# A graph attention layer: the Mish product in two halves, with the next group's clamp between them

## The chip, the cores and the metric

The kernel runs on one core of a Trainium2 chip. The metric is the device time of one execution, in microseconds; the executions of the kernel before took 2433.11 to 2437.27 us, with a median of 2434.49 us over three.

## The reference

One layer of graph attention over 12500 nodes of 256 features and 200000 edges, sorted by their receiving node, then a residual sum and a layer norm. There are 8 heads of 32 features.

```python
def mish(x):
    return x * jnp.tanh(jax.nn.softplus(x))
sent = jnp.einsum('ed,dhk->ehk', nodes[senders], Wi) + bi
recv = jnp.einsum('ed,dhk->ehk', nodes[receivers], Wj) + bj
x = mish(sent + recv)
logits = jnp.einsum('ehk,k->eh', x, a_w) + a_b
maxs = jax.ops.segment_max(logits, receivers, num_segments=n)
unnorm = jnp.exp(logits - maxs[receivers])
denom = jax.ops.segment_sum(unnorm, receivers, num_segments=n)
weights = unnorm / denom[receivers]
messages = sent * weights[:, :, None]
out = jax.ops.segment_sum(messages, receivers, num_segments=n)
...
x = _layernorm(x + out, axis=-1)
```

## The kernel before

A first stage (some 250 us) multiplies all nodes by the two weight matrices and writes the rows back to memory. Then comes the stage of this case. The edges are cut into 107 windows of 1872 edges; a window is held as 15 tiles of 128 edges (TILES), and the tiles are dealt out to 4 groups (GROUPS) of 4, 4, 4 and 3 tiles. Every engine runs the same double loop in its own program: over windows i, and in each over four slots g = 0 to 3. In a slot each engine does one group's share of every pipeline stage, and `behind(i, g, lag)` names the group that a stage works on, `lag` slots back. The order inside a slot is written by hand and is the same in every window; the engines meet only through counting semaphores.

What one group passes through:

1. POOL gathers the senders' rows with indirect DMAs, one for each tile (L658), 15 in a window, six slots ahead. A buffer comes free when PE has done its last sum with it (out_done).
2. PE builds z, the sum of sent and received features, turned so that features lie on partitions: transposes of the gathered rows (L889) and matmuls with the receivers' rows (L892). z_ps has two buffers (par = g % 2), each of two halves hf of 128 features by 4 x 128 edges, one PSUM bank each.
3. Mish is z times (1 - 2 / ((1 + e^z)^2 + 1)). ScalarE takes the first exponential of z (L744); VectorE cuts it at 1e9, the clamp (L1139, on e_buf in place); ScalarE squares 1 + e (L780) and takes the logarithm (L789), and at the start of the next slot the second exponential, of minus the logarithm (L739). VectorE forms the product (e - 0.5) * z (L1112), which reads e_buf and z_ps and writes h_buf; the factor that is missing lies in the score weights.
4. PE reduces h_buf to the scores of the heads (L904), one slot later. h_done frees z_ps for PE's next z in this buffer (two groups on) and starts the scores.
5. Per window, VectorE scans the scores (L1160, L1161, L1177, L1212) to find each segment's maximum, with a carry from PE (L932, L933); PE spreads the segment marks (L941) and turns the difference (L943); ScalarE takes the weights' exponentials (L768, L769).
6. VectorE multiplies rows by weights (L1120, `messages`), PE sums them into the nodes (L951), and VectorE and ScalarE do the layer norm in small steps (L1081, L1086 and others, `refine_a` to `refine_d`).

VectorE also builds the selection tiles (L1171), which PE turns (L925) and ScalarE copies (L750).

ScalarE's slot: second exponential of the last group (L739), first exponential of this group (L744), copy (L750), small steps of some slots, square (L780), logarithm (L789). VectorE's slot: product of the last group (L1112), in slot 0 two Newton steps (L1081, L1086), clamp of this group (L1139), and then everything else. PE's slot: z (L889, L892), scores of two groups back (L904), turnings (L925), the per-window steps of some slots, sums (L951).

Of the kernel before, what the change touches and what calls it, by code (L numbers as in the profile page):

```python
# [8 lines left out]
ALU = mybir.AluOpType  # L9
# [7 lines left out]
GROUPS = 4  # L17
# [10 lines left out]
E_MAX = 1.0e9  # L28
# [52 lines left out]
def behind(i, g, lag):  # L81

    s = g - lag
    return i.shift(s // GROUPS), s % GROUPS


def width(g):

    return len(range(g, TILES, GROUPS))


def gnn_program(nc, x, src, dst, wi, bi, wj, bj, aw, ab, out):
# [22 lines left out]
    with ctx:  # L115
        def sb(name, shape, dt=F32):
            return ctx.enter_context(nc.sbuf_tensor(name, shape, dt))

        def sem(name):
            return ctx.enter_context(nc.semaphore(name))  # L120
# [43 lines left out]
        e_buf = sb("e_buf", [P, 2, 2, WIDE * P])  # L164
        h_buf = sb("h_buf", [P, 2, 2, WIDE * P])
# [71 lines left out]
        z_ps = ctx.enter_context(nc.psum_tensor("z_ps", [P, 2, 2, WIDE * P], F32))  # L237
# [64 lines left out]
        exp_done = sem("exp_done")  # L302
        cut_done = sem("cut_done")
# [3 lines left out]
        h_done = sem("h_done")  # L307
# [522 lines left out]
        def _(pe):  # L830
# [41 lines left out]
            def blocks_path():  # L872

                def slot(i, g):

                    par = g % 2

                    if i.exists:
                        k, n = i.buf, width(g)
                        pe.wait_ge(selT_done, i.count(GROUPS, g + 1))  # L880
                        if g == 0:
                            pe.wait_ge(r_in[k], i.uses(16))
                        pe.wait_ge(gathered[k][g], i.uses(16 * n))
                        if i.positive(GROUPS, g - 1):
                            pe.wait_ge(h_done, i.count(GROUPS, g - 1))
                        for hf in range(2):
                            f = slice(hf * P, (hf + 1) * P)
                            for t in range(n):
                                pe.matmul(z_ps[:, par, hf, t * P:(t + 1) * P], s_buf[:, k, g + GROUPS * t, f],  # L889
                                          ident[:, :], is_transpose=True, start=t == 0, stop=False)  # L890
                            for part in range(2):
                                last = pe.matmul(z_ps[:, par, hf, 0:n * P], r_buf[:, k, part, f], selT[:, par, 0:n * P],  # L892
                                                 start=False, stop=part == 1)
                        last.then_inc(z_done, 1)

                    j, h = behind(i, g, 2)
                    if j.exists:
                        pe.wait_ge(h_done, j.count(GROUPS, h + 1))
                        if h == 0:
                            pe.wait_ge(lt_done, j.count(1, 4))  # L900
                        for hf in range(2):
                            for t in range(width(h)):
                                at_end = h == max(v for v in range(GROUPS) if t < width(v))
                                last = pe.matmul(lt_ps[32 * t:32 * t + 32, :], score_w[:, h, hf, :],  # L904
                                                 h_buf[:, par, hf, t * P:(t + 1) * P],
                                                 start=h == 0 and hf == 0, stop=at_end and hf == 1,
                                                 tile_position=(0, 32 * t))
                        last.then_inc(score_done, 1)

                    m = i.shift(3)  # L910
                    if g == 1 and m.exists:
                        pe.wait_ge(rows_in[m.half], m.half_uses(48))
                        if m.positive(1):
                            pe.wait_ge(lt_done, m.count(1))
                        pe.sem_inc(pe_passed, 1)
                        pe.transpose(tcol_ps, rows[:, m.half, :],
                                     ident[0:2 * TILES + 1, 0:2 * TILES + 1]).then_inc(rows_turned, 1)

                    j, h = behind(i, g, -2)
                    if j.exists:  # L920
                        pe.wait_ge(sel_done, j.count(GROUPS, h + 1))
                        if j.positive(GROUPS, h):
                            pe.wait_ge(selT_done, j.count(GROUPS, h))
                        for t in range(width(h)):
                            last = pe.transpose(selT_ps[:, t * P:(t + 1) * P], sel[:, j.buf, h + GROUPS * t, :],  # L925
                                                ident[:, :])
                        last.then_inc(selT_tr, 1)

                    b = i.shift(-1)
                    if g == 3 and b.exists:  # L930
                        pe.wait_ge(scan_done, b.count(1, 1))
                        pe.matmul(carry_ps[:, 0:1], from_before[:, :], fwd[:, P - 1:P], start=True, stop=True)  # L932
                        pe.matmul(carry_ps[:, 1:2], from_after[:, :], bwd[:, 0:1], start=True,  # L933
                                  stop=True).then_inc(carry_done, 1)
                    b, a = i.shift(-2), i.shift(-1)
                    if g == 0 and b.exists:
                        pe.wait_ge(diff_done, b.count(1, 1))
                    if g == 0 and a.exists:
                        pe.wait_ge(steps_in[a.half], a.half_uses(32))
                        pe.sem_inc(pe_passed, 1)  # L940
                        pe.matmul(pen_ps, rep[:, :], steps[:, a.half, :], start=True, stop=True).then_inc(pen_done, 1)  # L941
                    if g == 0 and b.exists:
                        pe.transpose(turned_ps, diff[:, :], ident[:, :]).then_inc(turned_done, 1)  # L943

                    j, h = behind(i, g, 10)
                    if j.exists:
                        pe.wait_ge(msg_done, j.count(GROUPS, h + 1))
                        if h == 0 and j.positive(1):
                            pe.wait_ge(acc_read, j.count(1))
                        for t in range(h, TILES, GROUPS):  # L950
                            last = pe.matmul(acc_ps, sel[:, j.buf, t, :], s_buf[:, j.buf, t, :],  # L951
                                             start=t == 0, stop=h == GROUPS - 1 and t + GROUPS >= TILES)
                        last.then_inc(out_done, 1)

                def body(i):
                    for g in range(GROUPS):
                        slot(i, g)

                iterations(pe, body, first=-3, last=windows + 4)
# [24 lines left out]
        def _(dve):  # L984
# [98 lines left out]
            def refine_b(before):  # L1083

                dve.wait_ge(newton, before * 4 + 1)
                dve.tensor_tensor(nt[:, 1:2], nt[:, 0:1], rs0[:, :], ALU.mult).then_inc(newton, 1)  # L1086
# [16 lines left out]

            def blocks_path():

                def mish(j, h, par):

                    w = width(h) * P
                    if j.positive(GROUPS, h - 1):
                        dve.wait_ge(score_done, j.count(GROUPS, h - 1))  # L1110
                    dve.wait_ge(r_done, j.count(GROUPS, h + 1))
                    dve.scalar_tensor_tensor(h_buf[:, par, :, 0:w], e_buf[:, par, :, 0:w], 0.5, z_ps[:, par, :, 0:w],  # L1112
                                             ALU.subtract, ALU.mult).then_inc(h_done, 1)

                def messages(j, h):
# [7 lines left out]
                def slot(i, g):  # L1123

                    par, cols = g % 2, width(g) * P
                    before, third, fourth, coming = i.shift(-1), i.shift(-3), i.shift(-4), i.shift(3)

                    j, h = behind(i, g, 1)
                    if j.exists:
                        mish(j, h, 1 - par)  # L1130

                    if g == 0 and fourth.exists:
                        refine_a(fourth.count(1))
                    if g == 0 and fourth.exists:
                        refine_b(fourth.count(1))

                    if i.exists:
                        dve.wait_ge(exp_done, i.count(GROUPS, g + 1))
                        dve.tensor_scalar(e_buf[:, par, :, 0:cols], e_buf[:, par, :, 0:cols], E_MAX, None,  # L1139
                                          ALU.min).then_inc(cut_done, 1)  # L1140

                    if g == 1 and third.exists:
                        dve.wait_ge(out_done, third.count(GROUPS, GROUPS))
# [10 lines left out]
                    j, h = behind(i, g, 8)  # L1154
# [9 lines left out]
                    j, h = behind(i, g, -4)  # L1164
# [23 lines left out]
                    j, h = behind(i, g, 8)  # L1188
# [31 lines left out]
                def body(i):  # L1220
                    for g in range(GROUPS):
                        slot(i, g)
# [158 lines left out]
```

## Time and profile before

| | us | share of the span |
|---|---|---|
| median of three executions | 2434.49 | |
| the profiled execution | 2435.07 | |
| its span | 2433.3 | |
| PE busy (matmuls) | 2318.4 | 95% |
| VectorE busy | 2107.7 | 87% |
| ScalarE busy | 2029.1 | 83% |
| POOL busy | 1717.2 | 71% |

The shares are means over the projection stage, the ramps and the steady windows. The ends of matmuls are modelled, so that a busy PE is not necessarily a full one; the starts are what was recorded. An operation of VectorE or ScalarE is shown until its end, and the next one of the same engine may start up to 0.1 us before it.

### The profile page before, as it was taken

The numbers are of one execution on the slowest core, as the hardware profiler recorded it, in microseconds if no ns is written. First come the engines' busy times: TensorE is split into PE (matmuls) and PEld (weight loads), VectorE is DVE, ScalarE is ACT, GpSimd is POOL, SyncE is SP. The second block draws the span as 40 slices with busy tenths as digits, with TensorE's granted clock in tenths as the row PEclk, the third lists the DMA queues.
The fourth block names the chain that finished last, engine by engine and source line by source line (L and its number), as shares of the span: only waits on it lengthen the run. The fifth ranks groups of instructions, "written<-read, shape, count | busy, mean of one in ns | idle before, by whom it ended". The sixth has DMA issues, their size and how long they took to land.

```text
span 2433.3 us, 59390 instructions
## 1 busy us (share of the span) xinstructions
PE 2318.4 (95%) x17807; PEld 1753.9 (72%) x17807; DVE 2107.7 (87%) x5175; ACT 2029.1 (83%) x2980; POOL 1717.2 (71%) x1829
## 2 busy tenths in 40 slices
PE   3997799999999999999999999999999999999997
PEld 2775577777777777777777777777777777777775
DVE  4776589988899989998999888889998999899987
ACT  1333899999999999999999999999999999999994
POOL 3555777777777777777777777777777777777770
PEclk8998899999999999999999999999999999999999
DMA  6787444444444444444444444444444444444440
GB/s 188 271 290 247 131 128 130 130 129 128 128 127 125 123 126 125 125 122 126 124 125 123 126 124 124 124 125 125 124 124 125 126 124 124 125 126 124 135 119 20
DMA packets 167463, 329.27 MB, mean 135 GB/s; under 512 B 46332, under 2 KB 92002, under 8 KB 167379
## 3 DMA queue, kind: packets, MB, share of 16 engines
q0 software_dynamic: 90208, 252.28, 34.8%
q1 hardware_dynamic: 77202, 76.35, 10.7%
q8 instruction: 26, 0.43, 0.1%
q14 instruction: 27, 0.21, 0.0%
HBM read 273.42 MB, written 56.64 MB: 136 GB/s over the span
## 4 chain that ended last, share of the span: by engine, by line
ACT 42%; DVE 29%; issue 19%; PE 6%; DMA 2%; DVEq 1%; POOL 1%; POOLq 0%; SPq 0%; ACTq 0%
ACT e_buf L780 14%; ACT e_buf L789 14%; ACT e_buf L739 14%; DVE e_buf L1139 11%; DVE h_buf L1112 4%; DVE s_buf L1120 4%; PE z_ps L849 3%; DVE sel L1171 2%; DVE fwd L1177 2%; DVE top L1212 2%; DMA received_rows<-rhl 1%; PE pm L951 1%; DVE nt L1081 1%; DVE dl L1208 1%; DMA xt<-in_x_dram 1%
## 5 line engine op out<-in xcount | busy, mean ns | idle before, releaser
L658 POOL DMA_INDIRECT s_buf<-sent_rows,src_i x1605 | 1597.5, 995 | 548.9 <-issue 500.1
L951 PE MATMUL pm<-s_buf,sel 128*128 128x264 f32 x3210 | 795.1, 390 | 2.1 <-DVE y L1182 2.1
L1112 DVE SCALAR_TENSOR_TENSOR h_buf<-e_buf,z_ps 128x1024 f32<-128x1024 f32 (+1 forms) x428 | 494.1, 1155 | 224.1 <-ACT e_buf L739 217.3
L951 PEld LDWEIGHTS pm<-s_buf,sel 128*128 128x128 f32 x3210 | 583.8, 192 | 80.3 <-issue 3.1
L892 PE MATMUL z_ps<-selT,r_buf 128*128 128x512 f32 (+1 forms) x1712 | 586.4, 424 | 0.0
L780 ACT ACTIVATE e_buf<-e_buf 128x1024 f32<-128x1024 f32 (+1 forms) x428 | 430.7, 1006 | 180.2 <-DVE e_buf L1139 180.2
L889 PE MATMUL z_ps<-ident,s_buf 128*128 128x128 f32 x3210 | 500.7, 276 | 37.5 <-DVE h_buf L1112 17.4
L889 PEld LDWEIGHTS z_ps<-ident,s_buf 128*128 128x128 f32 x3210 | 386.4, 141 | 194.8 <-ACT selT L750 75.3
L1120 DVE TENSOR_TENSOR s_buf<-s_buf,pm 128x1024 f32<-128x1024 f32 (+1 forms) x428 | 486.8, 1137 | 0.2 <-ACT s_buf L769 0.2
L739 ACT ACTIVATE e_buf<-e_buf 128x1024 f32<-128x1024 f32 (+1 forms) x428 | 429.8, 1004 | 13.6
L789 ACT ACTIVATE e_buf<-e_buf 128x1024 f32<-128x1024 f32 (+1 forms) x428 | 430.6, 1006 | 10.3
L744 ACT ACTIVATE e_buf<-z_ps 128x1024 f32<-128x1024 f32 (+1 forms) x428 | 407.9, 953 | 4.5 <-PE z_ps L892 4.5
L1171 DVE TENSOR_SCALAR sel<-node_col,dl 128x128 f32<-128x128 f32 x1605 | 356.6, 295 | 0.0
L1139 DVE TENSOR_SCALAR e_buf<-e_buf 128x1024 f32<-128x1024 f32 (+1 forms) x428 | 283.8, 663 | 7.8 <-ACT e_buf L744 7.8
L904 PE MATMUL pm<-h_buf,score_w 128*32 128x128 f32 x6420 | 275.5, 279 | 0.0
L925 PE MATMUL pm<-ident,sel 128*128 128x128 f32 x1605 | 270.3, 288 | 0.8 <-ACT selT L750 0.8
L904 PEld LDWEIGHTS pm<-h_buf,score_w 128*32 128x32 f32 x6420 | 160.4, 109 | 143.8 <-issue 143.4
L892 PEld LDWEIGHTS z_ps<-selT,r_buf 128*128 128x128 f32 x1712 | 260.6, 192 | 0.0
L750 ACT ACTIVATE selT<-pm 128x512 fp32r<-128x512 f32 (+1 forms) x428 | 240.8, 563 | 2.2 <-PE pm L925 2.1
L925 PEld LDWEIGHTS pm<-ident,sel 128*128 128x128 f32 x1605 | 168.4, 141 | 69.4 <-issue 63.7
L849 PE MATMUL z_ps<-w_part,xT_part 128*128 128x512 f32 x588 | 165.8, 420 | 17.7 <-DVE xT_part L1050 17.5
L849 PEld LDWEIGHTS z_ps<-w_part,xT_part 128*128 128x128 f32 x588 | 106.5, 195 | 43.6 <-DVE xT_part L1050 22.1
(108 smaller groups left out, 1510.0 us busy)
## 6 DMA issues: line engine op xcount, KB each, us to landing
r_buf<-received_rows SPq DMA_DIRECT2D x107, 256.0 KB, 2.8
s_buf<-sent_rows,src_i POOLq DMA_INDIRECT x1605
received_rows<-rhl POOLq DMA_DIRECT2D x98, 256.0 KB, 3.3
x_buf<-in_x_dram SPq DMA_DIRECT2D x106, 128.0 KB, 2.1
out_dram<-y_buf SPq DMA_DIRECT2D x106, 128.0 KB
sent_rows<-sr POOLq DMA_DIRECT2D x98, 128.0 KB, 3.1
xt<-in_x_dram SPq DMA_DIRECT2D x97, 128.0 KB, 3.5
sel<-dst_padded POOLq DMA_DIRECT2D x3, 781.5 KB, 6.0
```

The source lines that it names most:

```text
L658: pool.indirect_dma_start(out=s_buf[:, k, t, 0:D], out_offset=None, in_=s_dram, in_offset=bass.IndirectOffsetOnAxis(ap=src_i[:, k, t:t + 1 ...
L739: act.activation(e_buf[:, 1 - par, :, 0:w], e_buf[:, 1 - par, :, 0:w], ACT.Exp, scale=-1.0).then_inc(r_done, 1)
L780: act.activation(e_buf[:, par, :, 0:cols], e_buf[:, par, :, 0:cols], ACT.Square, bias=1.0).then_inc(sq_done, 1)
L789: act.activation(e_buf[:, par, :, 0:cols], e_buf[:, par, :, 0:cols], ACT.Ln, bias=1.0).then_inc(ln_done, 1)
L889: pe.matmul(z_ps[:, par, hf, t * P:(t + 1) * P], s_buf[:, k, g + GROUPS * t, f], ident[:, :], is_transpose=True, start=t == 0, stop=False)
L892: last = pe.matmul(z_ps[:, par, hf, 0:n * P], r_buf[:, k, part, f], selT[:, par, 0:n * P], start=False, stop=part == 1)
L904: last = pe.matmul(lt_ps[32 * t:32 * t + 32, :], score_w[:, h, hf, :], h_buf[:, par, hf, t * P:(t + 1) * P], start=h == 0 and hf == 0, sto ...
L925: last = pe.transpose(selT_ps[:, t * P:(t + 1) * P], sel[:, j.buf, h + GROUPS * t, :], ident[:, :])
L951: last = pe.matmul(acc_ps, sel[:, j.buf, t, :], s_buf[:, j.buf, t, :], start=t == 0, stop=h == GROUPS - 1 and t + GROUPS >= TILES)
L1112: dve.scalar_tensor_tensor(h_buf[:, par, :, 0:w], e_buf[:, par, :, 0:w], 0.5, z_ps[:, par, :, 0:w], ALU.subtract, ALU.mult).then_inc(h_don ...
L1120: dve.tensor_tensor(sent, sent, weights[:, :, :, None].broadcast_to([P, width(h), HEADS, HD]), ALU.mult).then_inc(msg_done, 1)
L1139: dve.tensor_scalar(e_buf[:, par, :, 0:cols], e_buf[:, par, :, 0:cols], E_MAX, None, ALU.min).then_inc(cut_done, 1)
```

## The change

The product L1112 was one instruction over both halves hf of a group. Now `mish` takes hf and works on one half, 128 x 512 elements (384 for the group of three tiles), and counts h_done up once for each, so that every count of h_done is made twice as large. VectorE's slot becomes: half 0 of the last group's product, clamp of this group, half 1 of the product, the two Newton steps, then the rest as before. The wait for score_done (h_buf is free) stands ahead of half 0 only. PE waits for each half of h_done ahead of the transposes into the same half of z_ps, where it waited once for both; its scores wait for both halves, as before. The second exponential (L739) stays one instruction over both halves.

```diff
@@ -881,9 +881,9 @@
                         pe.wait_ge(gathered[k][g], i.uses(16 * n))
-                        if i.positive(GROUPS, g - 1):
-                            pe.wait_ge(h_done, i.count(GROUPS, g - 1))
                         for hf in range(2):
+                            if i.positive(2 * GROUPS, 2 * (g - 2) + hf + 1):
+                                pe.wait_ge(h_done, i.count(2 * GROUPS, 2 * (g - 2) + hf + 1))
                             f = slice(hf * P, (hf + 1) * P)
...
@@ -895,7 +895,7 @@
-                        pe.wait_ge(h_done, j.count(GROUPS, h + 1))
+                        pe.wait_ge(h_done, j.count(2 * GROUPS, 2 * h + 2))
...
@@ -1103,13 +1103,13 @@
-                def mish(j, h, par):
+                def mish(j, h, par, hf):
 
                     w = width(h) * P
-                    if j.positive(GROUPS, h - 1):
+                    if hf == 0 and j.positive(GROUPS, h - 1):
                         dve.wait_ge(score_done, j.count(GROUPS, h - 1))
                     dve.wait_ge(r_done, j.count(GROUPS, h + 1))
-                    dve.scalar_tensor_tensor(h_buf[:, par, :, 0:w], e_buf[:, par, :, 0:w], 0.5, z_ps[:, par, :, 0:w],
+                    dve.scalar_tensor_tensor(h_buf[:, par, hf, 0:w], e_buf[:, par, hf, 0:w], 0.5, z_ps[:, par, hf, 0:w],
                                              ALU.subtract, ALU.mult).then_inc(h_done, 1)
...
@@ -1127,17 +1127,21 @@
                     if j.exists:
-                        mish(j, h, 1 - par)
+                        mish(j, h, 1 - par, 0)
+
+                    if i.exists:
+                        dve.wait_ge(exp_done, i.count(GROUPS, g + 1))
+                        dve.tensor_scalar(e_buf[:, par, :, 0:cols], e_buf[:, par, :, 0:cols], E_MAX, None,
+                                          ALU.min).then_inc(cut_done, 1)
+
+                    j, h = behind(i, g, 1)
+                    if j.exists:
+                        mish(j, h, 1 - par, 1)
 
                     if g == 0 and fourth.exists:
                         refine_a(fourth.count(1))
                     if g == 0 and fourth.exists:
                         refine_b(fourth.count(1))
-
-                    if i.exists:
-                        dve.wait_ge(exp_done, i.count(GROUPS, g + 1))
-                        dve.tensor_scalar(e_buf[:, par, :, 0:cols], e_buf[:, par, :, 0:cols], E_MAX, None,
-                                          ALU.min).then_inc(cut_done, 1)
```

## Rows read from the trace of the kernel before

**Rows 1.** The page, part 4: the chain that ended last, by engine.

```profile
ACT 42%; DVE 29%; issue 19%; PE 6%; DMA 2%; DVEq 1%; POOL 1%; POOLq 0%; SPq 0%; ACTq 0%
```

**Rows 2.** Steady stretch: busy us of PE, PEld, DVE, ACT, POOL; then clock.

```profile
1000.00:1400.00 400.00, 394.25 (x3161) 298.12 (x3160) 360.48 (x893) 362.02 (x516) 296.19 (x299) 1.00 0.43 125
```

**Rows 3.** Groups by shape, 600:2200: xcount, busy us, mean ns, idle before.

```profile
L658 POOL DMA_INDIRECT s_buf<-sent_rows,src_i x1193 | 1188.8, 996 | 411.6 <-issue 380.8 <-PE pm L951 30.9
...
L1112 DVE SCALAR_TENSOR_TENSOR h_buf<-e_buf,z_ps 128x1024 f32<-128x1024 f32 x239 | 291.9, 1221 | 144.9 <-ACT e_buf L739 143.9 <-PE pm L904 1.0
...
L1112 DVE SCALAR_TENSOR_TENSOR h_buf<-e_buf,z_ps 128x768 f32<-128x768 f32 x79 | 75.4, 955 | 7.5 <-ACT e_buf L739 5.0
```

**Rows 4.** Timeline, one slot: start us, us, engine, line, out<-in, [idle before <-releaser].

```profile
1162.20 1.06 ACT L739 ACTIVATE e_buf<-e_buf 128x1024 f32<-128x1024 f32 x1
...
1163.16 1.01 ACT L744 ACTIVATE e_buf<-z_ps 128x1024 f32<-128x1024 f32 x1
1163.36 1.22 DVE L1112 SCALAR_TENSOR_TENSOR h_buf<-e_buf,z_ps 128x1024 f32<-128x1024 f32 x1 [0.31 <-ACT e_buf L739]
...
1164.17 1.13 POOL L658 DMA_INDIRECT s_buf<-sent_rows,src_i  x1 [0.30 <-issue]
1164.50 0.69 DVE L1139 TENSOR_SCALAR e_buf<-e_buf 128x1024 f32<-128x1024 f32 x1
...
1165.22 1.06 ACT L780 ACTIVATE e_buf<-e_buf 128x1024 f32<-128x1024 f32 x1 [0.56 <-DVE e_buf L1139]
```

**Rows 5.** Timeline, the three slots that follow: L744, L1139, L780.

```profile
1168.36 0.79 ACT L744 ACTIVATE e_buf<-z_ps 128x768 f32<-128x768 f32 x1
...
1169.70 0.55 DVE L1139 TENSOR_SCALAR e_buf<-e_buf 128x768 f32<-128x768 f32 x1
...
1170.29 0.84 ACT L780 ACTIVATE e_buf<-e_buf 128x768 f32<-128x768 f32 x1 [0.47 <-DVE e_buf L1139]
...
1172.80 1.01 ACT L744 ACTIVATE e_buf<-z_ps 128x1024 f32<-128x1024 f32 x1
...
1174.93 1.06 ACT L780 ACTIVATE e_buf<-e_buf 128x1024 f32<-128x1024 f32 x1 [0.29 <-DVE e_buf L1139]
...
1178.08 1.01 ACT L744 ACTIVATE e_buf<-z_ps 128x1024 f32<-128x1024 f32 x1
...
1180.13 1.06 ACT L780 ACTIVATE e_buf<-e_buf 128x1024 f32<-128x1024 f32 x1 [0.32 <-DVE e_buf L1139]
```

**Rows 6.** Groups by shape, VectorE, 100 to 300 us: 512 elements from z_ps.

```profile
L1065 DVE TENSOR_TENSOR sr<-z_ps,bias 128x512 f32<-128x512 f32 x72 | 49.7, 691 | 12.0 <-PE z_ps L849 9.8
```

**Rows 7.** Timeline, PE in the same window: sums, z, turnings, followers.

```profile
1162.27 0.66 PE L925 MATMUL pm<-ident,sel 128*128 128x128 f32 x4
...
1162.76 1.95 PE L951 MATMUL pm<-s_buf,sel 128*128 128x264 f32 x8
...
1164.73 0.52 PE L889 MATMUL z_ps<-ident,s_buf 128*128 128x128 f32 x3
...
1166.79 0.66 PE L925 MATMUL pm<-ident,sel 128*128 128x128 f32 x4
...
1167.34 0.38 PE L932 MATMUL pm<-fwd,from_before 128*128 128x1 f32 x2
...
1167.81 2.03 PE L951 MATMUL pm<-s_buf,sel 128*128 128x264 f32 x8
...
1169.93 0.63 PE L889 MATMUL z_ps<-ident,s_buf 128*128 128x128 f32 x4
...
1172.42 0.65 PE L925 MATMUL pm<-ident,sel 128*128 128x128 f32 x4
...
1173.10 0.46 PE L941 MATMUL pm<-steps,rep 15*128 15x129 f32 x2
...
1173.65 1.95 PE L951 MATMUL pm<-s_buf,sel 128*128 128x264 f32 x8
...
1175.43 0.60 PE L889 MATMUL z_ps<-ident,s_buf 128*128 128x128 f32 x4
```

## The prediction

> **What bounds the kernel now.** I read the page first, for the busy shares and the chain that ended last; then the busy time of a steady stretch, to see whether the shares hold there; then the groups of instructions with their waits; last the timeline of one window, because no share tells which wait ends last. The chain runs mostly through ACT (42%) and DVE (29%) and hardly through PE (6%) [rows 1]. Yet in the steady stretch PE is busy 394.25 us of 400, DVE 360, ACT 362, at a granted clock of 1.00 [rows 2]. POOL issues 15 gathers in a window, and 1193 of them lie in 1600 us [rows 3]: 79.5 windows, 20.12 us each. Nearly the whole span is this one window, repeated 107 times with a ramp at each end; I count 105.
>
> A window has four slots, and the handover in each is the same [rows 4]. ScalarE ends the second exponential of the last group (L739) at 1162.20 + 1.06 = 1163.26. Call that the zero of the slot. VectorE starts the product (L1112) at +0.10 and takes 1.22; the clamp (L1139) starts at +1.24 and takes 0.69; ScalarE's square (L780) starts at +1.96, 0.03 behind the clamp. ScalarE has by then sat idle for 0.56 us. Its first exponential of the new group (L744) was over at 1163.16 + 1.01 = +0.91. So the clamp could have started 0.33 us earlier, but stood behind a product that nobody on ScalarE waits for. In this window ScalarE waits for the clamp 0.56, 0.47, 0.29 and 0.32 us [rows 4, 5]. VectorE for its part waits for L739 144.9 + 7.5 us in 79.5 windows, 1.92 us a window [rows 3]. The two engines wait for each other by turns, and PE runs alongside, nearly full.
>
> **What the change does, part by part.** *The price of a half.* 1024 elements take 1221 ns and 768 take 955 [rows 3]: 1.04 ns an element and 157 ns fixed. A half of 512 is 157 + 532 = 0.69 us, one of 384 is 0.56. The nearest row of an operation of 512 elements that also reads z_ps is L1065 at 691 ns [rows 6], which agrees. In the queue the next instruction starts 0.08 before the end of the product (1164.50 against 1164.58) [rows 4], so a half occupies 0.61 and two 1.22 against 1.14: about +0.08 a slot, 0.3 us a window. From below, it costs nothing if the fixed part is all hidden; from above, the whole 157 ns, 0.63 a window. I take 0.3. The profile shows this fixed part; "Perfetto Trace Analysis" of the Trainium skill, section "Optimizing Scalar/DVE Operations", has some 125 ns per VectorE instruction on PSUM and advises grouping where the engine is saturated. By its figure the split would be an estimated 0.5 us a window, within those bounds; the advice speaks against this change, and the section also allows breaking up instructions where other engines starve.
>
> *The clamp comes earlier.* Half 0 of the product runs from +0.10 to about +0.71 in the queue. The clamp then waits for L744 (+0.91), starts some 0.04 later and takes 0.69, and the square can start 0.03 after it: L744's end + 0.76 for four tiles, + 0.62 for three. Slot by slot, with the times of L744 and L780 [rows 4, 5]: 1164.17 + 0.76 = 1164.93 against 1165.22, 0.29 gained; 1169.15 + 0.62 = 1169.77, but ScalarE is itself busy to 1170.29 - 0.47 = 1169.82, 0.47 gained; 1173.81 + 0.76 = 1174.57, ScalarE busy to 1174.64, 0.29 gained; 1179.09 + 0.76 = 1179.85 against 1180.13, 0.28 gained. Sum 1.33 us a window. In the slot of group 0 the two small Newton steps (L1081, L1086) also leave the path ahead of the clamp; that is in the 0.29, since ScalarE then has its own work there.
>
> *Half 1 and all behind it come later.* Half 1 starts at about +1.56 and ends at +2.24, where the whole product ended at +1.32. VectorE's other work (scans, selections, messages, statistics) thus starts about 0.3 later in the slot than before. Cover for that is the 1.92 us a window in which VectorE waits for L739: its own work is 20.12 - 1.92 = 18.2, with the split 18.5, and up to 0.9 of new waiting between half 0 and the clamp (0.95 - 0.71 = 0.24 in two slots, none ahead of the three-tile clamp, 0.38 behind the three-tile product). That is at most 19.4.
>
> *PE's waits.* PE's transposes of the next group wait for half 0 only, and the second half of them for half 1. Queued behind that wait are the scores, the turning of the selections and the sums. In the slot shown, PE could start at 1162.76 + 1.78, that is +1.28. It reaches the second half of a three-tile group less than half of the way to L925 later (1166.79 - 1164.73 = 2.06, scores included) [rows 7], at +2.0 to +2.3, while half 1 is ready at about +2.3: a stall of up to 0.3 if PE runs early, none if PE is the late one. SP issues loads on z_done, pen_done and yx_done, with a window or more of lead; POOL gathers when PE has freed a buffer. Neither queue gets a new wait. The extra waits in PE's and VectorE's queues themselves I cost at nothing: they are dispatched while a matmul or clamp runs.
>
> *What is late next: PE.* Its busy share hides gaps, since the ends of matmuls are modelled, so I compare starts of like groups [rows 7]. Eight sums (L951) to the next z (L889) take 1175.43 - 1173.65 = 1.78 us at the quickest; 1.97 from 1162.76, so 0.19 idle; 2.12 from 1167.81, of which 0.08 is in the sums themselves (2.03 against 1.95), so 0.26 idle. Four turnings (L925) to what follows take 0.49 at the quickest (1162.27 to 1162.76), 0.55 ahead of L932 and 0.68 ahead of L941: 0.06 and 0.19 idle. The fourth slot has six sums and nothing to compare; I count no gap in it. PE thus idles 0.70 us a window, where it waits for products, scans and differences of VectorE, and its own work is 19.42.
>
> *POOL.* 411.6 us idle over 1193 gathers is 0.345 each, of which 0.30 precedes every gather [rows 3, 4]; the rest is 0.67 a window, so POOL's own work is 19.45. It runs up to six slots ahead of its use, and so may fall a little behind each window before anyone waits.
>
> **The sum.** Floors of a window: ScalarE 20.12 - 1.33 = 18.8, VectorE 18.5 to 19.4, PE 19.42, POOL 19.45. Three queues lie within 0.1 us, so I don't take PE's whole 0.70 but 0.62: 19.50 a window. 105 x 0.62 = 65 us. The profiled execution took 2435.07 us (its span 2433.3), 0.6 above the median of the three runs, 2434.49. 2435 - 65 = 2370. All of PE's idle time gives 2435 - 73 = 2362.
>
> **The rivals.** *ScalarE alone sets the end* (PE's gaps are not its floor): 105 x 1.33 = 140 us, 2295. Against: PE's starts. 0.03.
> *VectorE gets late*: it reaches half 0 after L739 is done, and only part of the clamp's lead is left. Its work behind the clamp moves by 0.3 to 0.4 a slot, and in the slot shown its present wait is 0.31 [rows 4]. Then about 0.3 a window remains: 2404. 0.15.
> *POOL's gathers get longer.* One takes 996 ns in the mean, but 1.13 us where the clamp starts beside it [rows 3, 4]. If denser VectorE work adds 0.3 a window, POOL holds 19.75 and the gain is 0.37: 2396. 0.08. The Trainium skill ("SBUF — State Buffer", section "SBUF: two separate sides") says that the port pair shared by VectorE and GpSimd is locked for a whole instruction; the stretched gather agrees, and by that rule this is the rival.
> *PE waits for VectorE's late products (slower).* L932 waits for the scans, with 0.06 of idle, L941 for the difference, with 0.19. If both come 0.45 later and z's gaps (0.45 together) close, PE's window is 20.12 + 0.90 - 0.45 = 20.57, and 47 us are lost: 2482. It decides from the point at which the delay exceeds what PE itself is late. For: these two waits are the tightest in the kernel. Against: VectorE has 1.92 of slack a window to catch up. 0.09.
> *The change doesn't do what it says*: half 0 and the clamp start so late that the square comes no earlier: 2435. It takes a VectorE that is always late, against its 1.92. 0.05.
>
> **The numbers.** The forecast has 0.60, with its own range 2358 to 2385. The range 2350 to 2410 takes in the late VectorE and POOL rivals and the two prices of a half (0 or 0.63 a window, some 30 us if VectorE were the bound); it leaves out 0.17. Faster by over 0.2% 0.86, within 0.2% 0.05, slower 0.09; 0.2% is about what a measurement of this kernel can tell from no change.
>
> **What would show it.** L1112 as 856 instructions of about 0.69 and 0.56 us; ScalarE's waits for the clamp down from 1.64 us a window to under 0.9; a window of 19.5 us; PE's gaps ahead of z gone; the gap between half 0 and the clamp about 0.2. I am wrong if halves take over 0.8 us, if PE stands before L932 or L941 for over 0.3, or if VectorE no longer waits at all ahead of half 0 and the window stays at 20.

## The result, and the profile after

The changed kernel takes 2419.54 us (2418.57 to 2421.85, five runs) against 2434.5: a ratio of 0.9938 with a 95% interval of 0.9924 to 0.9953. That is faster by 15 us, where 65 were forecast, and above the range of 2350 to 2410. The profiled execution has a span of 2416.8.

The chain of the page (part 4) now runs through PE, where it ran through ScalarE and VectorE [rows 1]:

```profile
PE 63%; DVE 13%; issue 11%; ACT 6%; POOL 3%; DMA 3%; DVEq 0%; SPq 0%; POOLq 0%; ACTq 0%
...
L1112 DVE SCALAR_TENSOR_TENSOR h_buf<-e_buf,z_ps 128x512 f32<-128x512 f32 (+1 forms) x856 | 549.9, 642 | 113.7 <-issue 72.2
...
L780 ACT ACTIVATE e_buf<-e_buf 128x1024 f32<-128x1024 f32 (+1 forms) x428 | 431.2, 1007 | 110.0 <-DVE e_buf L1134 109.2
```

The page of the kernel before has this for the square:

```profile
L780 ACT ACTIVATE e_buf<-e_buf 128x1024 f32<-128x1024 f32 (+1 forms) x428 | 430.7, 1006 | 180.2 <-DVE e_buf L1139 180.2
```

So the step meant to happen did: ScalarE's wait for the clamp over the whole span fell to 110 us from 180, and PE leads. In the groups by shape of the steady stretch from 600 to 2200 us, the halves cost what was reckoned, and one of them stands out:

```profile
L658 POOL DMA_INDIRECT s_buf<-sent_rows,src_i x1198 | 1183.3, 988 | 418.0 <-issue 360.9 <-PE pm L951 57.1
...
L1112 DVE SCALAR_TENSOR_TENSOR h_buf<-e_buf,z_ps 128x512 f32<-128x512 f32 x475 | 320.3, 674 | 17.3 <-ACT e_buf L739 17.3
...
L1112 DVE SCALAR_TENSOR_TENSOR h_buf<-e_buf,z_ps 128x384 f32<-128x384 f32 x160 | 87.5, 547 | 65.6 <-issue 65.6
```

A half takes 674 and 547 ns (reckoned: 0.69 and 0.56). But the half of the three-tile group has an idle time of 65.6 us before it, in 20 places, put down to "issue": nothing that the profile can name. Before, the product's idle time was put down to L739 [rows 3]. Its place is always the same. First VectorE around such a place in the kernel before, then in the changed one (timelines; columns as in rows 4):

```profile
1212.84 0.29 DVE L1218 TENSOR_TENSOR diff<-logit,top 128x128 f32<-128x128 f32 x1
1213.39 0.95 DVE L1112 SCALAR_TENSOR_TENSOR h_buf<-e_buf,z_ps 128x768 f32<-128x768 f32 x1 [0.25 <-ACT e_buf L739]
```

```profile
881.89 0.29 DVE L1222 TENSOR_TENSOR diff<-logit,top 128x128 f32<-128x128 f32 x1
...
885.35 0.55 DVE L1112 SCALAR_TENSOR_TENSOR h_buf<-e_buf,z_ps 128x384 f32<-128x384 f32 x1 [3.17 <-issue]
885.82 0.68 DVE L1134 TENSOR_SCALAR e_buf<-e_buf 128x1024 f32<-128x1024 f32 x1
885.96 0.42 PEld L889 LDWEIGHTS z_ps<-ident,s_buf 128*128 128x128 f32 x4 [1.43 <-DVE h_buf L1112]
885.96 0.66 PE L889 MATMUL z_ps<-ident,s_buf 128*128 128x128 f32 x4 [1.01 <-DVE h_buf L1112]
...
886.54 1.06 ACT L780 ACTIVATE e_buf<-e_buf 128x1024 f32<-128x1024 f32 x1 [2.90 <-DVE e_buf L1134]
```

This is the end of a turn of VectorE's loop, which holds four windows and is run 23 times. Before, the product follows 0.55 us after the start of the last operation of the turn; now 3.46. PE stands for 1.01 us and ScalarE for 2.90. The windows of one turn, cut at the layer norm's logarithm on ScalarE (busy us of PE, PEld, DVE, ACT and POOL, then clock and DMA), show that what is wrong with the changed kernel is there:

```profile
840.01:859.32 19.31, 19.31 (x161) 15.23 (x160) 18.43 (x50) 18.43 (x27) 14.26 (x16) 1.00 0.44 128
859.32:878.63 19.31, 19.31 (x161) 15.24 (x160) 18.37 (x50) 18.43 (x27) 14.74 (x16) 1.00 0.46 131
878.63:901.12 22.49, 20.58 (x161) 14.86 (x160) 18.36 (x50) 18.44 (x28) 15.67 (x16) 1.00 0.40 119
901.12:920.49 19.37, 19.37 (x161) 15.24 (x160) 18.44 (x50) 18.42 (x27) 14.47 (x15) 1.00 0.43 125
```

Three windows take 19.3 to 19.4 us, less than the 19.50 of the forecast; the one with the turn takes 22.49. Over all turns the means are 19.37, 19.33, 19.32 and 22.57, against 20.11, 20.12, 20.07 and 20.37 before. The DMA queues of the steady stretch, 600 to 2200 us, name the matter. Before there are two rows and no other, after there is a third:

```profile
q0 software_dynamic: 57270, 156.46, 33.7%
q1 hardware_dynamic: 44054, 43.58, 9.4%
```

```profile
q0 software_dynamic: 57451, 156.95, 34.2%
q1 hardware_dynamic: 43766, 43.32, 9.4%
q14 instruction: 99, 0.81, 0.2%
```

99 packets of 8 KB fetch instructions in a stretch where the kernel before fetched none, five in each turn. Three of the five follow the branch back: those of one turn start at 883.3, 886.0 and 888.7 us, the branch is at 882.0, and VectorE's next instruction issues at 885.16. Counted in all of VectorE's records (one for each instruction), from branch to branch, a turn has 287 where it had 271. The waits that are instructions of their own number 36 in both, so the 16 more are the halves. The two later fetches of a turn fall near its records 138 and 262 to 264, some 125 apart.

### The profile page after: what moved, and what is told of

Same layout as the page of the kernel before. It is cut to its first block, busy times and chain, and to the rows that moved or that the text cites. A ratio compares the mean times of both kernels' runs of the same rounds, so it can differ in the third digit from the quotient of the medians.

```text
span 2416.8 us, 60439 instructions
## 1 busy us (share of the span) xinstructions
PE 2286.3 (95%) x17807; PEld 1759.6 (73%) x17807; DVE 2137.6 (88%) x5603; ACT 2047.2 (85%) x2980; POOL 1703.5 (70%) x1829
## 4 chain that ended last, share of the span: by engine, by line
PE 63%; DVE 13%; issue 11%; ACT 6%; POOL 3%; DMA 3%; DVEq 0%; SPq 0%; POOLq 0%; ACTq 0%
PE pm L951 21%; PE z_ps L892 10%; PE z_ps L889 10%; PE pm L904 7%; PE pm L925 7%; DVE h_buf L1112 3%; POOL s_buf L658 3%; PE z_ps L849 3%; ACT e_buf L789 2%; ACT e_buf L780 2%; DVE e_buf L1134 2%; DVE sel L1175 2%; PE pm L941 1%; DMA received_rows<-rhl 1%; ACT e_buf L739 1%
## 5 line engine op out<-in xcount | busy, mean ns | idle before, releaser
L1112 DVE SCALAR_TENSOR_TENSOR h_buf<-e_buf,z_ps 128x512 f32<-128x512 f32 (+1 forms) x856 | 549.9, 642 | 113.7 <-issue 72.2
L889 PEld LDWEIGHTS z_ps<-ident,s_buf 128*128 128x128 f32 x3210 | 394.5, 141 | 187.1 <-DVE h_buf L1112 88.2
L780 ACT ACTIVATE e_buf<-e_buf 128x1024 f32<-128x1024 f32 (+1 forms) x428 | 431.2, 1007 | 110.0 <-DVE e_buf L1134 109.2
L739 ACT ACTIVATE e_buf<-e_buf 128x1024 f32<-128x1024 f32 (+1 forms) x428 | 430.2, 1005 | 13.6
L744 ACT ACTIVATE e_buf<-z_ps 128x1024 f32<-128x1024 f32 (+1 forms) x428 | 409.0, 956 | 6.4 <-PE z_ps L892 4.6
L925 PEld LDWEIGHTS pm<-ident,sel 128*128 128x128 f32 x1605 | 168.5, 141 | 69.5 <-issue 64.0
```

The source lines that it names most:

```text
L739: act.activation(e_buf[:, 1 - par, :, 0:w], e_buf[:, 1 - par, :, 0:w], ACT.Exp, scale=-1.0).then_inc(r_done, 1)
L744: act.activation(e_buf[:, par, :, 0:cols], z_ps[:, par, :, 0:cols], ACT.Exp).then_inc(exp_done, 1)
L780: act.activation(e_buf[:, par, :, 0:cols], e_buf[:, par, :, 0:cols], ACT.Square, bias=1.0).then_inc(sq_done, 1)
L1112: dve.scalar_tensor_tensor(h_buf[:, par, hf, 0:w], e_buf[:, par, hf, 0:w], 0.5, z_ps[:, par, hf, 0:w], ALU.subtract, ALU.mult).then_inc(h_ ...
```

## The experiments

The theory after this first look: VectorE's instruction memory holds the loop of the kernel before, whole, and not that of the changed one, because of where the longer loop lies. From the fetches I reckoned blocks of 128 instructions. The loop of the changed kernel starts some 119 into a block and touches four; the one before has 31 fewer records ahead of it, so it starts at some 88 and touches three. The rivals: the loop is too long wherever it lies; or the pause isn't what costs the time.

**The place of the loop.** In the kernels that follow, memsets of one element are put at the head of VectorE's program, where it waits for its first input. Lines after the new ones have higher numbers: by 1 on PE and ScalarE, by 3 on VectorE.

```diff
         eps_sb = sb("eps_sb", [P, 1])
+        pad_sb = sb("pad_sb", [1, 256])
...
             dve.memset(eps_sb[:, :], EPS).then_inc(s_dve_const, 1)
+            for n in range(48):
+                dve.memset(pad_sb[:, n:n + 1], 0.0)
```

> The changed kernel, with 48 VectorE memsets of one element each at the head of VectorE's program, where it waits for its first input. Nothing in the loop differs; only the place of the loop in VectorE's program is later by 48 instructions. Theory 'place': the 3.2 us that VectorE loses at each of the 23 turns of its loop (and the five instruction fetches of 8 KB in a turn) come from the loop's code lying across four fetch blocks; moved by 48 it lies in three, the fetches and the pause vanish, the window of each turn that takes 22.57 us falls to about 19.6, and the time is 2419.5 - 23 x 2.9 = about 2353 (2345 to 2362). Rival 'length': 287 instructions in a loop are too many wherever they lie (271 were not): 2420 to 2423, pauses unchanged. Rival 'the pause only shows where engines queue': time unchanged although the fetches vanish.

Measured: 2350.01 us (2348.87 to 2351.12), a ratio of 0.9653 to the kernel before, interval 0.964 to 0.9666. The pause is gone, and so are the fetches (one packet of queue q14 in the stretch, where there were 99). I call this kernel the padded change from here on. The windows of a turn, and the page's chain:

```profile
842.29:861.64 19.35, 19.35 (x161) 15.23 (x160) 18.55 (x50) 18.43 (x27) 14.78 (x16) 1.00 0.44 131
861.64:881.13 19.49, 19.49 (x161) 15.25 (x160) 18.82 (x50) 18.46 (x28) 14.92 (x16) 1.00 0.43 128
881.13:900.49 19.36, 19.36 (x161) 15.24 (x160) 18.57 (x50) 18.45 (x28) 14.79 (x16) 1.00 0.46 130
900.49:919.82 19.33, 19.33 (x160) 15.22 (x160) 18.54 (x50) 18.43 (x27) 14.76 (x16) 1.00 0.44 130
```

```profile
PE 90%; DMA 2%; DVE 2%; issue 2%; ACT 2%; POOL 1%; SPq 0%; POOLq 0%; DVEq 0%; ACTq 0%
PE pm L952 30%; PE z_ps L893 15%; PE z_ps L890 15%; PE pm L905 10%; PE pm L926 10%; PE z_ps L850 3%; PE pm L942 2%; PE pm L944 1%; PE pm L933 1%; DMA received_rows<-rhl 1%; PE pm L934 1%; PE pm L917 1%; DMA xt<-in_x_dram 1%; PE z_ps L859 1%
```

48 instructions more, none of which does anything, make the changed kernel 69.5 us faster. The rivals fall. The same for the kernel before, moved to where the loop would cross (30 instead of 48):

> The kernel before, with 30 such memsets at the head of VectorE's program: the same loop of 271 instructions, moved to nearly the place it has in the changed kernel (it starts one instruction earlier). Theory 'place': it now crosses a fetch block more too, VectorE pauses 3.2 us at each of 23 turns, of which some 1 us is taken up by its slack: 2434.5 + 23 x 2.2 = about 2485 (2470 to 2505). Rival 'length': 271 instructions still fit, 2434 to 2438.

Measured: 2502.53 us, ratio 1.0279 (1.0265 to 1.0293). VectorE at one of its turns, and the queues of the stretch:

```profile
904.67 0.29 DVE L1221 TENSOR_TENSOR diff<-logit,top 128x128 f32<-128x128 f32 x1
908.56 0.95 DVE L1115 SCALAR_TENSOR_TENSOR h_buf<-e_buf,z_ps 128x768 f32<-128x768 f32 x1 [3.59 <-issue]
```

```profile
q14 instruction: 95, 0.78, 0.1%
```

A loop of 271 instructions pauses too, so length isn't the matter. The loss is 68 us, 3.1 a turn (23.50 against 20.37). I had expected 2485, with some 1 us of each pause caught up; nothing of it is. Three further places of the changed kernel's loop tell how far the edge is known:

> As with 48, but 112 memsets: by the trace of the changed kernel a fetch falls on instructions 9, 137 and 265 of the loop, so blocks are 128 long and the loop has to begin at most 97 instructions into one; with 112 more it begins 103 in. Theory 'place', with blocks of 128: the pauses are back, 2418 to 2428. If blocks were longer, or any shift of this size cured it: 2345 to 2362, as with 48.

Measured: 2411.79 us (2410.68 to 2416.34), pauses of 2.9 to 3.5 us. Outside again, as reckoned, but below the range of 2418 to 2428: 8 us under the unpadded kernel, 0.3 us a turn (22.27 in the window against 22.57). The traces show what differs. By the reckoning, the unpadded loop enters its second block at its 10th record, this one at its 26th. VectorE right behind the pause, in the unpadded change and then with 112 memsets:

```profile
886.88 0.15 DVE L1081 SCALAR_TENSOR_TENSOR nt<-mv,rs 128x1 f32<-128x1 f32 x1
887.74 0.16 DVE L1086 TENSOR_TENSOR nt<-nt,rs 128x1 f32<-128x1 f32 x1 [0.71 <-DVE nt L1081]
```

```profile
882.30 0.15 DVE L1084 SCALAR_TENSOR_TENSOR nt<-mv,rs 128x1 f32<-128x1 f32 x1
882.49 0.16 DVE L1089 TENSOR_TENSOR nt<-nt,rs 128x1 f32<-128x1 f32 x1
```

In the unpadded change the 10th record (L1086) starts 0.66 us later behind the branch, in the mean of 20 turns, than in the padded one: a second pause, just where the reckoning puts the edge of a block. The kernel before, moved by 30, starts at 118 and should enter its second block at its 11th record; there it is the 11th (L1094) that starts late, by 1.03 us. With 112 memsets nothing is late there. So the traces give the edge to one instruction. That this second pause makes up the 0.3 us a turn is my reading and is not tested.

> The change with 100 memsets ahead. By the reckoning from the fetches (blocks of 128 instructions, loop of 287 free of pauses where it begins at most 97 instructions into a block; unpadded 119, so with 100 more 91) it lies just inside: no pause, 2349 to 2358. With 112 it was outside, 2411.8. If the edge lay elsewhere than reckoned, about 2412 to 2420.

Measured: 2353.75 us. Inside.

> The change with 176 memsets, 128 more than the 48 that cured it. Theory 'the place within a block of 128 decides': no pause, about 2350 to 2360 (the 128 further memsets may cost up to some us at the start). If the place within 256 decided, so that 48 and 176 differ: pauses, 2412 to 2425.

Measured: 2352.99 us. Seven places in all agree. With a loop of 287, starts at 39, 91 and again 39 (one block further) are free, 103 and 119 pause; with one of 271, 88 is free and 118 pauses. All follow one rule: a loop that touches at most three blocks of 128 runs without fetches, and one that touches a fourth is fetched again at each turn. "Runtime: NRT & Kernel Launch" of the Trainium skill, section "Instruction fetch mechanics", says that a taken branch whose target is no longer held stalls for a fetch, which these traces confirm (3 us). It gives 512 instructions in pages of 256. Two pages of 256 don't fit these runs: a loop of 287 would then pause only at the last 30 of 256 starts, and the unpadded kernel and the one with 112, whose starts are 112 apart, could not both pause. The measurement decides, for blocks of 128. The total of 512, which would be four of them, is not contradicted by these runs.

**What each part of the change is worth,** with the pause out of the way. Split alone:

```diff
                         mish(j, h, 1 - par, 0)
+                        mish(j, h, 1 - par, 1)
+
+                    if g == 0 and fourth.exists:
+                        refine_a(fourth.count(1))
+                    if g == 0 and fourth.exists:
+                        refine_b(fourth.count(1))
 
                     if i.exists:
...
-                    j, h = behind(i, g, 1)
-                    if j.exists:
-                        mish(j, h, 1 - par, 1)
-
-                    if g == 0 and fourth.exists:
-                        refine_a(fourth.count(1))
-                    if g == 0 and fourth.exists:
-                        refine_b(fourth.count(1))
```

> Split alone: the two halves of the product back to back and the clamp behind them, as in the kernel before; PE's waits by halves as in the change; 48 memsets ahead, so that no pause is expected. This prices a half. Theory: a half occupies VectorE 0.6 us, the clamp comes some 0.07 us later in each slot, a window grows from 20.12 to 20.2 to 20.4 us: 2440 to 2468. Rival 'PE's finer waits are what gained': under 2430.

Measured: 2460.58 us, ratio 1.0115 (1.0098 to 1.0132), a window of 20.42. Against 20.17 before, the split costs 0.25 us a window. The waits of the stretch (who <- for whom: total us, times, longest us) show the two engines by turns, as before, and one more:

```profile
ACT e_buf L781 <- DVE e_buf L1143: 151.7, 311, 0.6
DVE h_buf L1115 <- ACT e_buf L740: 151.1, 255, 1.0
...
PEld pm L933 <- DVE bwd L1165: 54.1, 79, 0.8
```

PE waits 54.1 us for the scans, where it waited 1.1 in the kernel before. The slower rival's mechanism is real when the clamp is not brought forward: VectorE's later work does reach PE. So the 0.25 is what the split costs in this kernel, and not VectorE's own extra time alone.

The clamp brought forward and the product left whole:

```diff
+                    if i.exists:
+                        dve.wait_ge(exp_done, i.count(GROUPS, g + 1))
+                        dve.tensor_scalar(e_buf[:, par, :, 0:cols], e_buf[:, par, :, 0:cols], E_MAX, None,
+                                          ALU.min).then_inc(cut_done, 1)
+
                     j, h = behind(i, g, 1)
                     if j.exists:
                         mish(j, h, 1 - par)
...
-                    if i.exists:
-                        dve.wait_ge(exp_done, i.count(GROUPS, g + 1))
-                        dve.tensor_scalar(e_buf[:, par, :, 0:cols], e_buf[:, par, :, 0:cols], E_MAX, None,
-                                          ALU.min).then_inc(cut_done, 1)
```

> The kernel before with the clamp ahead of the whole product, which stays one instruction; loop of 271 instructions at its old place, no pause expected. By the theory of the two engines' handover, ScalarE gets its clamp as early as in the change (or earlier), but z_ps, h_buf and all behind the product come 0.6 to 1.2 us later, so that PE waits: a window of 20.0 to 20.5 us, 2425 to 2470. Rival 'only the clamp's place matters, halves are needless': a window of 19.4, 2350 to 2370.

Measured: 2454.27 us, ratio 1.0086 (1.007 to 1.0102), a window of 20.31. Its waits:

```profile
DVE e_buf L1130 <- ACT e_buf L744: 156.7, 237, 1.1
PEld z_ps L889 <- issue: 112.5, 158, 1.1
...
ACT e_buf L744 <- PE z_ps L892: 60.4, 79, 0.8
...
PE z_ps L889 <- DVE h_buf L1112: 40.7, 80, 0.7
```

VectorE stands 156.7 us, 0.66 in each of 237 slots, ahead of a clamp that can't start yet, and then the product comes late for PE. Half 0 is what fills that hole. POOL's gathers are longer here too:

```profile
L658 POOL DMA_INDIRECT s_buf<-sent_rows,src_i x1185 | 1239.7, 1046 | 361.1 <-issue 337.1 <-PE pm L951 24.1
```

One takes 1046 ns in the mean (996 before [rows 3]), 1315 where it lies beside the clamp for over 0.2 us and 946 where it doesn't touch it, and the gap ahead of each is 0.305, the least there is. So POOL has next to nothing to spare in a window of 20.31 either; whether its longer gathers hold the kernel up, no run here tests.

PE waiting once for both halves:

```diff
+                        if i.positive(2 * GROUPS, 2 * (g - 2) + 2):
+                            pe.wait_ge(h_done, i.count(2 * GROUPS, 2 * (g - 2) + 2))
                         for hf in range(2):
-                            if i.positive(2 * GROUPS, 2 * (g - 2) + hf + 1):
-                                pe.wait_ge(h_done, i.count(2 * GROUPS, 2 * (g - 2) + hf + 1))
```

> The change with 48 memsets, but PE waits once for both halves ahead of z, as in the kernel before. Half 1 ends 0.9 us later in the slot than the whole product did, so z starts late, PE idles ahead of it and is no longer the bound. Theory: a window of 19.6 to 19.9 us against 19.38, 2375 to 2400. Rival 'PE runs late enough for either wait': 2350 to 2356.

Measured: 2391.34 us, ratio 0.9828 (0.9811 to 0.9844), a window of 19.73; weights wait for the product 68.5 us:

```profile
PEld z_ps L890 <- DVE h_buf L1115: 68.5, 162, 0.6
```

**Is PE the bound?** Four transposes more on PE in each window, in the padded change and in the kernel before:

```diff
                     if g == 0 and b.exists:
+                        for _ in range(4):
+                            pe.transpose(turned_ps, diff[:, :], ident[:, :])
                         pe.transpose(turned_ps, diff[:, :], ident[:, :]).then_inc(turned_done, 1)
```

> The change with 48 memsets and four more transposes a window on PE, copies of the one that turns the scores' difference. They start 0.11 us apart, so PE's own work grows by 0.44 us a window. Theory 'PE is the bound at 19.4 us': all of it is paid, 2350 + 107 x 0.44 = 2397 (2388 to 2402). Rival 'POOL or VectorE is the bound': under 2370.

Measured: 2395.74 us, 45.7 more than without them, that is 0.43 for each of 107 windows: all of it is paid. POOL, which had none to spare in the padded change (see below), now has some:

```profile
L659 POOL DMA_INDIRECT s_buf<-sent_rows,src_i x1218 | 1195.4, 981 | 404.6 <-issue 355.2 <-PE pm L954 49.4
```

> The kernel before with the same four more transposes. By the starts in its trace PE idles 0.70 us a window there, so most of the 0.44 is hidden: 2434 to 2446. Rival 'PE was the bound already': 2475 to 2485.

Measured: 2431.22 us (2429.86 to 2434.7), ratio 0.999 (0.9981 to 1.0), a little under the 2434 to 2446 expected: nothing is paid. PE has room for at least the 0.43 us of the four transposes in each window of the kernel before, and none in the padded change.

## Why the prediction was wrong

**The mechanism, and the floors: right.** "The clamp comes earlier", "half 1 and all behind it come later", "what is late next: PE" hold one by one. Taken apart by the runs: the split, with PE's waits by halves, costs 26.5 us (2434.1 to 2460.6); the clamp between the halves then gives 110.6 (to 2350.0). Of that, 41.3 need PE's waits by halves: without them the kernel stands at 2391.3. In the padded change ScalarE waits for the clamp 27.7 us in 82.5 windows, 0.34 a window against 1.64 in the window of rows 4 and 5 (expected: under 0.9). The price of the split was taken at 0.3 us a window, and with the halves together the window grew by 0.25; the estimate from "Perfetto Trace Analysis" of the Trainium skill, 0.5, was too high here. PE's own work was put at 19.42 from gaps between starts [rows 7]; the window of the padded change is 19.39, and the windows away from the turn in the unpadded one are 19.37, 19.33 and 19.32. POOL's gathers did not grow in the mean (988 ns against 996 [rows 3]), so that rival is out. POOL is full as well: 1238 gathers with 377.2 us of idle time, 0.305 each, which is the gap that precedes every one:

```profile
L659 POOL DMA_INDIRECT s_buf<-sent_rows,src_i x1238 | 1223.3, 988 | 377.2 <-issue 358.0 <-PE pm L952 19.2
```

A group's last gather ends only some 4 us before PE's first transpose of its rows, where it was some 18 to 20 in the kernel before. The four transposes show that PE is a limit; whether POOL alone would also hold 19.39, no run here shows. "POOL's own work is 19.45" was no floor, though. In the padded change a gather takes 1059 ns where it lies beside the clamp for over 0.2 us and 947 where it doesn't touch it, and 15 x (0.947 + 0.305) is 18.8.

**What failed is one step:** the price of the split, "about +0.08 a slot, 0.3 us a window", taken as run time alone. I asked what the 16 more instructions of a turn take, and not where they lie; the place of the loop I put at nothing, without a reason or a word. What the runs showed in its place is a pause of VectorE at each branch back, because the longer loop touches a fourth block of 128 instructions. "The extra waits in PE's and VectorE's queues themselves I cost at nothing" is not what failed: with those waits in, the padded change has a window of 19.39. The sum lacked a term: the 22 branches back between 23 turns, at 22.57 - 19.47 = 3.10 us each, 68 us, and the two kernels differ by 69.5. With the term in it, 2370 + 68 would have come out at 2438, above the 2419.5 measured: the other error is the next.

**A size that was off.** Without pauses the change gives 84 us, not 65. "Three queues lie within 0.1 us, so I don't take PE's whole 0.70 but 0.62" was caution without a row behind it; the window fell by 20.17 - 19.39 = 0.78, about 80 us in all. All of PE's idle time was given back, and the windows at the turns, at 20.37 before, came down to 19.47 too. The other 5 us lie ahead of the first layer norm's logarithm, which comes at 318.6 us instead of 323.4. I can't put them down to the change: with 100 memsets it comes at 323.1, and that kernel is 3.7 us slower than the one with 48.

**The rivals.** ScalarE alone: out, the window stops at 19.39. VectorE late: out, the square waits only 0.34 us a window for the clamp. The slower one has its mechanism shown in the kernel with the halves together, but not in the change. None of the rivals was the one that came.

**Why the pause is paid in full.** VectorE had 1.92 us a window to spare in the kernel before [rows 3], so I'd have expected a pause of 3 to be partly caught up. It isn't, in either kernel. From the branch to VectorE's next record the unpadded change takes 3.30 us in the mean and the moved kernel 3.48, against 0.30 and 0.28 without fetches; that is 3.0 and 3.2 more, and a turn costs 3.10 and 3.13. My reading is that VectorE and ScalarE wait for each other in every slot, so that what one loses the other can't make up, and that behind the change PE has no spare time at all; no run takes the two apart.

## What to carry to other kernels

Count what a change adds to the code of a loop, not only what it takes to run. Compare the queues of instruction fetches in the steady stretch before and after, and look at the first instruction behind the branch back. Where a loop is refetched at each turn, moving it by a few dozen idle instructions, or shortening it, is a repair to try before the change itself is judged. An instruction that waits for a neighbour's early result is best preceded by a piece of work cut to the length of that wait; and when the clamp's wait went, the next limit could be read beforehand from the starts of like groups on PE.

## What the hardware showed that I had not expected

- VectorE fetches no instructions over the turns of a loop of 271 or 287 that touches three blocks of 128, and five packets of 8 KB a turn once the loop touches a fourth; the branch back then takes about 3.3 us instead of 0.3. PE's loop, which has 636 weight loads and 636 matmuls a turn, pauses in neither kernel: its next record follows the branch by 0.05 us.
- A gather on POOL takes longer where VectorE's clamp runs beside it: 1059 ns against 947 in the padded change, 1315 against 946 with the clamp ahead of the whole product.
- Place alone decides, at a resolution of 12 instructions: 100 memsets ahead of the loop give 2353.75 us, 112 give 2411.79. Where a block's edge lies close behind the branch, a second pause stands just at it, at the 10th record of the loop in one kernel and at the 11th in the other.
- A loop that touches four blocks is fetched with five packets a turn, one more than it touches. That the engine fetches one block ahead, and that this pushes out the first one, is my reading of the order of the fetches; no run here tests it.
